# Inverse roots of two layer norms on GpSimd, as a power of -0.5

## What was changed

For the second and the third norm (`n` = 1, 2) `ln_scalar` and the reciprocal are gone. GpSimd waits for the variances and raises them to -0.5 in place, with a tensor of -0.5 as the exponent. Its calls stand in its own queue: behind `normalise` in steps 2, 4 and 6, ahead of the last entry's query split, and behind the last `values`. The first norm keeps the square root and the reciprocal.

```diff
         def ln_rows(dve, n, t0, t1, k):
-            dve.wait_ge(std_ready, k)
-            nc.vector.reciprocal(rstd[:, t0:t1], std[:, t0:t1]).then_inc(rstd_ready, 1)
+
+            if n == 0:
+                dve.wait_ge(std_ready, k)
+                nc.vector.reciprocal(rstd[:, t0:t1], std[:, t0:t1]).then_inc(rstd_ready, 1)
             dve.wait_ge(rstd_ready, k)
...
+            nc.gpsimd.memset(minus_half[:], -0.5).then_inc(halves_ready, 1)
...
+            def inverse_roots(t0, t1, k):
+                pool.wait_ge(var_ready, k)
+                nc.gpsimd.tensor_tensor(rstd[:, t0:t1], rstd[:, t0:t1], minus_half[:, t0:t1], ALU.pow).then_inc(rstd_ready, 1)
...
                 normalise(LAST + k, k)
+                if k == 2:
+                    pool.wait_ge(halves_ready, 1)
+                if k in (2, 4, 6):
+                    b = k // 2 - 1
+                    inverse_roots(QT * b, QT * (b + 1), B + b + 1)
                 if k in (4, 6):
                     split_queries(k - 3)
             for m in range(2 * DC, B * DC):
+                if m == 3 * DC:
+                    inverse_roots(3 * QT, NT, 2 * B)
                 split_queries(m)
...
                 values(b)
 
+            inverse_roots(0, NT - QT, 2 * B + 1)
+            inverse_roots(NT - QT, NT, 2 * B + 2)
...
                 if st.more:
                     copy_vs(n + 1, 1 - st.par)
-                if k in (2, 4, 6):
-                    b = k // 2 - 1
-                    ln_scalar(act, QT * b, QT * (b + 1), B + b + 1)
...
                 copy_oT(HP * B - 1)
-                ln_scalar(act, 3 * QT, 4 * QT, B + 4)
                 copy_mT(0)
...
-                at = {NG - 2: (ROOTS_AT, lambda: ln_scalar(act, 0, NT - QT, 2 * B + 1)),
-                      NG - 1: (EXP_AT, lambda: exp_logits(0, 0, NT - QT))}.get(g)
+                at = {NG - 1: (EXP_AT, lambda: exp_logits(0, 0, NT - QT))}.get(g)
                 cross_group((B - 1) * NG + g, g < NG - 1, at)
 
-            ln_scalar(act, NT - QT, NT, 2 * B + 2)
```

More of the change, by code:

```diff
@@ L48 @@
 EPS = 1e-5
-ROOTS_AT, EXP_AT = 10, 15
+EXP_AT = 15
 AHEAD = 17
@@ L74, in decoder_layer @@
         std = sb("std", [P, NT])
+        minus_half = sb("minus_half", [P, NT])
         rstd = sb("rstd", [P, NT])
@@ L196, in decoder_layer @@
         stats_ready, mv_ready, var_ready, std_ready = sem("stats_ready"), sem("mv_ready"), sem("var_ready"), sem("std_ready")
-        rstd_ready, xn_ready = sem("rstd_ready"), sem("xn_ready")
+        rstd_ready, xn_ready, halves_ready = sem("rstd_ready"), sem("xn_ready"), sem("halves_ready")
         turned, xnT_ready = sem("turned"), sem("xnT_ready")
```

## The program it belongs to

```python
def _layernorm(x, axis=-1, eps=1e-05):
    m = jnp.mean(x, axis=axis, keepdims=True)
    v = jnp.var(x, axis=axis, keepdims=True)
    return (x - m) / jnp.sqrt(v + eps)

x = x + _L0_attn_ref(_layernorm(x), w_qkv, w_out)       # 16 heads of 64, window 64, causal
x = x + _L0_xattn_ref(_layernorm(x), ctx, ctx)          # 16 heads of 16, softmax over 512 keys
x = x + _L0_ffn_ref(_layernorm(x), w_router, w1, w3, w2, sw1, sw3, sw2)
        # top 2 of 8 experts, silu(x w1) * (x w3) w2, hidden 512, and a shared expert
```

## Where the time went without the edit

| | before |
|---|---|
| median of 3 executions (lowest to highest) | 960.52 us (960.44 to 960.73) |
| profiled execution, own time | 962.84 us |
| its span | 961.1 us |
| PE busy | 903.2 us (94%) |
| DVE busy | 528.5 us (55%) |
| ACT busy | 426.5 us (44%) |
| POOL busy | 205.3 us (21%) |

### One profiled run, no edit

The page is one execution under the profiler, slowest core; times in us unless marked ns, Lnnn a source line. Parts: engine busy times, 40 slices in busy tenths (PEclk is TensorE's granted clock), DMA queues, the critical chain, the costliest instruction groups (busy, mean ns, idle before and its releaser), DMA issues.

```text
span 961.1 us, 17062 instructions
## 1 busy us (share of the span) xinstructions
PE 903.2 (94%) x5790; PEld 522.9 (54%) x5791; DVE 528.5 (55%) x935; ACT 426.5 (44%) x1113; POOL 205.3 (21%) x249
## 2 busy tenths in 40 slices
PE   5999999999999976999999998899999999999997
PEld 3667767776776753233222321555556666666664
DVE  6656676666667778678778776362222222222225
ACT  3745455445446651577777777331112222222210
POOL 2645412112211542200000000007501111111120
PEclk9999999999999997699999999899999999999999
DMA  7931120000000131144333322152311111111107
GB/s 220 218 82 40 56 82 5 16 5 16 6 22 1 56 77 34 39 105 111 99 89 87 109 57 105 49 176 95 95 39 44 44 44 44 44 44 44 44 23 267
DMA packets 71448, 68.05 MB, mean 71 GB/s; under 512 B 15986, under 2 KB 62482, under 8 KB 71410
## 3 DMA queue, kind: packets, MB, share of 16 engines
q1 hardware_dynamic: 68002, 58.20, 22.3%
q0 software_dynamic: 3408, 9.34, 2.7%
HBM read 44.48 MB, written 22.88 MB: 70 GB/s over the span
## 4 chain that ended last, share of the span: by engine, by line
PE 82%; DVE 5%; issue 3%; POOL 3%; ACT 3%; DMA 2%; SPq 0%; POOLq 0%; ACTq 0%; DVEq 0%
PE ps L1445 15%; PE ps L1459 7%; PE ps L1209 7%; PE ps L1216 7%; PE ps L1116 6%; PE ps L1191 6%; PE ps L1100 6%; PE ps L1107 5%; PE ps L1169 5%; PE ps L1157 3%; POOL xsort L620 3%; PE ps L1135 3%; PE ps L1144 3%; PE ps L1383 2%; PE ps L1451 2%
## 5 line engine op out<-in xcount | busy, mean ns | idle before, releaser
L842 DVE TENSOR_REDUCE xnm<-ps 128x2 f32<-128x1024 f32 x128 | 151.1, 1220 | 41.8 <-PE ps L1191 41.1
L726 ACT ACTIVATE region_b<-ps 128x512 f32<-128x512 f32 x256 | 145.1, 594 | 54.3 <-PE ps L1209 50.1
L1445 PE MATMUL ps<-region_a,xn 128*128 x312 | 143.9, 604 | 0.1
L648 ACT ACTIVATE region_a<-ps,nmax 128x128 f32<-128x128 f32 x256 | 90.5, 366 | 68.6 <-DVE nmax L809 68.4
L548 POOL TENSOR_TENSOR region_a<-region_a,rinv 128x512 f32<-128x512 f32 x64 | 66.5, 1040 | 213.9 <-DVE rinv L815 213.9
L1209 PE MATMUL ps<-region_b 98*128 98x512 bf16 x256 | 93.1, 393 | 12.2 <-ACT region_b L726 10.5
L1034 DVE TENSOR_TENSOR region_b<-region_b,ps 128x512 f32<-128x512 f32 x39 | 26.8, 688 | 137.8 <-ACT region_b L775 137.8
L1445 PEld LDWEIGHTS ps<-region_a,xn 128*128 128x128 f32 x312 | 56.3, 190 | 61.1 <-issue 57.9
L1191 PE MATMUL ps<-region_b 96*128 96x512 bf16 x256 | 81.4, 403 | 6.1 <-DVE xnm L842 6.0
L775 ACT ACTIVATE region_b<-ps 128x512 f32<-128x512 f32 x39 | 23.3, 597 | 136.1 <-PE ps L1445 136.1
L626 POOL DMA_INDIRECT ydst<-xn,dest x39 | 37.7, 965 | 207.7 <-ACT xn L781 207.7
(11 more groups left out here) (138 smaller groups left out, 1228.8 us busy)
## 6 DMA issues: line engine op xcount, KB each, us to landing
region_a<-in_L_ffn_w_dram SPq DMA_DIRECT2D x16, 512.0 KB, 3.5
region_b<-scr_k SPq DMA_DIRECT2D x96, 64.0 KB, 2.4
xsort<-zrow SPq DMA_DIRECT2D x1, 4992.0 KB, 23.2
xn<-xsort SPq DMA_DIRECT2D x39, 128.0 KB, 2.1
region_b<-in_L_ffn_w_dram SPq DMA_DIRECT2D x8, 512.0 KB, 8.0
region_a<-ydst SPq DMA_DIRECT2D x8, 512.0 KB, 8.3
region_a<-in_L_attn_w_qkv_dram SPq DMA_DIRECT2D x16, 192.0 KB, 2.8
scr_k<-region_a SPq DMA_DIRECT2D x24, 128.0 KB
```

The costliest lines, as they stand in the source:

```text
L648: nc.scalar.activation(pr[:, b % 2, h, t, :], ps[:, SCORES + h, t * P:(t + 1) * P], ACT.Exp, bias=nmax[:, b % 2, j:j + 1], accum_out=rsum[ ...
L726: nc.scalar.activation(ex[:, k % 2, h, :], ps[:, 4 + u % 2, :], ACT.Exp).then_inc(ex_ready, 1)
L842: nc.vector.tensor_reduce(xnm[:, par, h, 2 * q2:2 * q2 + 2], ps[:, bank:bank + 2, :], AXX, ALU.max, negate=True).then_inc(nmax_ready, 1)
L1445: mm = nc.tensor.matmul(ps[:, bank, :], xgT[:, par, c, :], we[:, c, :], start=(c == 0), stop=(c == DC - 1))
```

## Expected

TensorE was taken to bound the kernel for 94% of its span. 2.82 us of ScalarE's queue plus most of 0.86 us gave about 3.7 us off, 960.5 to 956.8 us, 8 times in 10 between 954.5 and 959.2.

## Measured

The edit hardly moved the run time (-0.42%).

The changed kernel takes 958.7 us (median of 19 executions, 955.47 to 961.02) against 961.57 us for the kernel before in the same runs. The ratio is 0.9958, 95% interval 0.9944 to 0.9972; of 961.57 us that is 4.0 us less, 2.7 to 5.4. The ratio is not the quotient of these two medians: they lie 2.9 us apart, the means (962.61 and 958.57 us) 4.0, because the kernel before has a tail of long executions. The profiled execution took 957.51 us, its span is 955.8 us, against 961.1 us before.

The account below looks back on a forecast made before the run.

Parts of the forecast that it names:

- The detour: Third norm's first part: removing two table loads and the roots takes 2.82 us off ScalarE's queue, all on the path.
- The clock behind the stall: Eight value matmuls after the third norm's stall take 1.93 us against 1.07 before it; most of that 0.86 us returns.
- The second norm's loads: Before self attention's end: four pairs of 1.28 us, one at the finish, hide behind TensorE, busy 25.91 of 26 us.
- The power: On GpSimd, 4 or 12 columns: under 2.6 us costs nothing in the second norm's last quarter; other places have more room.
- The queries' splits: Moving the wait for the variances into GpSimd's queue delays two splits of the queries, whose readers come later.
- A power of 6 us: Software routine or first call: loses 7 us in finish, pair steps, last norm against 3.7 gained, so 964 us; slower: 0.07.

## Afterwards

### Why the prediction was right

The main cause of the measured gain is one detour in ScalarE's queue, beside the next to last cross attention group: a table load for the square root, a wait for the variances, the root, and a table load back to the exponential. TensorE and ScalarE take turns there, so TensorE stood 2.78 us for it. The stretch around it, from the output transposes that close the group ahead to those that close this one, takes 12.42 us with the detour gone instead of 16.22. With only those 12 tiles' roots moved to GpSimd the kernel took 0.9946 (0.9921 to 0.997) of its time before, at least as much off as the whole change (0.9958, 0.9944 to 0.9972). With the detour put back into the changed kernel, its result unused, the stretch took 16.25 us again.

- **The detour, forecast at 2.82 us of ScalarE's queue, all on the path.** Right in place and size: ScalarE's exponentials behind it end 2.93 us earlier, counted from the start of the stretch. The rows of the norm weren't what was gained: with the power they begin at 593.21 us, before at 592.94, with the stretch starting 0.71 us earlier; VectorE got them later, relative to the group, and it didn't matter. The Trainium skill, "ScalarE: Activation LUTs", section "What ACT_TABLE_LOAD costs", gives 1283 ns for a load, which the rows here show, and about 1380 ns of drain on top, 2.66 us for every switch. The trace decides otherwise on the drain: ScalarE's copy ended at 591.12 us, the load began at 591.14, and two loads with a root and a wait between them took 2.82 us in all, where two such switches would be an estimated 5.3 us by that page.
- **The clock behind the stall, forecast to bring back most of 0.86 us.** Right: the stretch gave 3.80 us against a sum of 3.7. The eight value matmuls after the stall took 1.93 us before and 1.06 after, and the granted clock of the window from 590 to 600 us rose from 0.83 to 1.00, that is, no part of it at the lower of the two levels, 1.2 GHz. Before the change TensorE was busy 1.12 of the 4.00 us from 591.2 to 595.2, still at a granted clock of 1.00; from 595.25 to 598.65 us it was busy 3.32 of 3.40 us at 0.50. The Trainium skill, "TensorE: Matmul & The Clock Gate", section "What's actually happening", says that activity holds the engine at 2.4 GHz and idling lets it fall to 1.2; these windows agree.
- **The second norm's loads, forecast to hide behind a busy TensorE.** They were worth nothing that can be measured: with that norm alone on GpSimd the time was 0.9997 (0.998 to 1.0013) of the kernel before, although eight loads, 10.3 us of ScalarE, were gone. The reason given holds for two of the four pairs. From 306 to 310 and from 328 to 332 us, around the first two, TensorE was busy all 4.00 us; the full stretch that the prediction cited ends at 336 us, and the other two pairs stand in steps where TensorE waits. At the third it waits 3.24 us for VectorE's copy before and 3.23 after, and then for ScalarE's copy, 2.20 and 1.39 us; but the second wait ends 6.04 us after the variances were begun in both kernels, set by VectorE's maximum and not by the loads. The load for the square root of the fourth stood in idle time of ScalarE, which then waited 5.70 us for the variances. So this step came out by VectorE's pace, which the prediction didn't look at: the result was forecast, half of its reason was not.
- **The power, forecast to fit if under 2.6 us for 4 tiles, with more room in the other places.** It takes 1.01 us for 4 columns and 2.27 for 12, and in the second norm nobody waits for it. For VectorE the other places did not have more room: it waited 2.39 us for the power of the 12 tiles, where it had waited 1.14 us for ScalarE's root, and 1.12 us for that of the last 4. That cost nothing because TensorE came later: to the first of the 12 tiles at 598.58 us, when their rows had begun at 593.21, and to the last 4 at 628.30, when their rows were done at 626.27. With every power taken twice the time was 0.9961 (0.9943 to 0.9978) of the kernel before. A power of 6 us, the rival that would have cost 7 us, had no row behind it and didn't come.
- **The queries' splits, forecast to be delayed without harm.** They were delayed: in the last pair step a split began 5.5 us ahead of the variances before the change and 1.2 us behind them after it, and the multiply of the probabilities behind it in GpSimd's queue began 0.8 us later, counted from the variances. Nothing measurable came of it, by the same 0.9997.
- **The time itself, 956.8 us forecast, 958.7 measured.** Inside the range of 954.5 to 959.2, but only 0.5 us inside, and that is partly luck. The start of the sum, 960.5 us from three executions, was 1.0 us low: in the runs beside the changed kernel the one before took 961.57, with executions between 960.14 and 967.68 us. The rest of the 1.9 us is the difference: 3.7 us were forecast, and the medians lie 2.9 us apart, though the ratio gives 4.0 (2.7 to 5.4).

What stays open: with the detour put back the changed kernel was still 2.2 us (0.8 to 3.7) below the kernel before, though its profiled execution shows the stall in full and agrees with the one before in each part. About 1 us of it goes with executions at a lower mean clock, of which the kernel before had 11 in 35 and this one 1 in 12. The second norm alone and the last 4 tiles alone (1.0003, 0.9977 to 1.0029) show no such gain, but their intervals reach down to it. One thing that moves between executions is the clock in the routing: the 48 router matmuls behind the stretch took 7.88, 7.29, 7.63 and 7.88 us in the four profiled kernels with the stall and 6.84, 6.79, 7.53 and 7.34 us in the four without it. They start 0.11 us apart at a granted clock of 1.00 and 0.21 us apart at 0.50, and the clock fell 2.8 us into them before the change, 3.9 us after it. A part of the gain may lie there, and none of the runs separates it.

### What to carry to other kernels

Here a table load cost what the engine behind it had to wait, not its 1.28 us: two loads out of sixteen were worth as much as the whole change. Look for the load whose next consumer is released by ScalarE, see what ScalarE itself was held by there (in the last pair step it was VectorE's maximum, and the loads cost nothing), and move only that one function to another engine; the sum is the wait in the timeline, plus what the work behind it loses at the lower clock. A slow operation on an idle engine was free here as long as the engine that sets the pace came, in the order of its own queue, later than the result; that VectorE waited up to 2.39 us in between did not matter.

### What the runs showed of the hardware

GpSimd's power is dear per element: eight more columns cost 2.27 - 1.01 = 1.26 us, 0.158 us each, while its multiply of 128x512 takes 1.04 us in all. For the few columns of a norm's roots that is nothing; 512 columns would take an estimated 81 us at that rate. The granted clock can fall while TensorE's records show no gap: before the change it fell inside the 48 router matmuls, which hold 25 of them in 2.74 us at 1.00 and 24 in 5.00 us at 0.50. And the same program's executions scatter by more than the effect studied here: the kernel before lay between 958.85 and 969.62 us in 35 executions, so that three executions within 0.3 us, which the prediction started from, said little about its median.
